# Routing of the first experts inside the planned front, and the state-space block of the back stage by tiles of 128 tokens

## The chip, the cores and the metric

The kernel runs on the eight cores of one Trainium2 chip. Each core takes 8 of the 64 batches and runs the same program on its own data; there is no traffic between cores. The time is the device time of the slowest core, in microseconds (us). Each core has TensorE (matrix products, into PSUM), VectorE, ScalarE, GpSimd and SyncE; in the profile they are PE (PEld: its weight loads), DVE, ACT, POOL and SP.

## The reference

Six residual blocks over x (64 batches of 64 tokens, 128 features), with a context of 128 rows for each batch:

```python
x = x + xattn0(layernorm(x), ctx)          # one head, biased query and key, softmax over 128 context rows
x = x + rglru(layernorm(x))                # 3 layers: causal conv of 4 taps, two gates, gated scan, output product, rms norm
x = x + experts0(layernorm(x))             # 8 experts; each takes its 16 best tokens of every batch, SiLU-gated
x = x + xattn1(ctx, ctx, layernorm(x))     # 16 heads of 8 features, masked softmax
x = x + state_space(layernorm(x))          # product to 2x256 channels, conv of 4 taps, SiLU, two 256x256 products, scan, gate, product
x = x + experts1(x)                        # 8 experts over all tokens, top-2 weights, own affine layernorm for each, GELU
```

In `experts0` the logits are `layernorm(x) @ router`, the affinities their softmax over the experts; for each batch and expert the 16 tokens of highest affinity are gathered, put through the expert and added back with their affinity. The state-space block is

```python
xp, gate = split(layernorm(x) @ W_in + b_in)
xc = silu(causal_conv(xp) + conv_b)
u  = (xc @ W_c + b_c) * sigmoid(xc @ W_d + b_d)
h  = h * exp(-softplus(log_delta)) + u * B ; y = sum(h * A)      # a scan over the 64 tokens of a batch
x  = x + (y * sigmoid(gate)) @ W_out + b_out
```

## The kernel before

A core has 512 tokens: four tiles of 128 tokens, which make two halves of 256. Nearly everything is float32. The program is three blocks with a barrier between them: `stage_front`, `stage_experts0` and `stage_back`. At the start of a block the semaphores of the block before are given back, which GpSimd does.

`stage_front` holds the first attention (steps `a_...`) and the three recurrent layers, by halves. The order of the steps on every engine is that of one list, `front_order()`: tasks with an engine, a length and needs go through a list scheduler, `plan`, whose priorities are the length of the way to the end plus the numbers of `EARLIER_FRONT`. TensorE is given warmers (`keep_warm`, a product of an identity into a bank that nobody reads) wherever the list leaves it idle, up to the last transposition. Loads: SP issues half 0 of x, both halves of the transposed context `ctxT`, the context, and then weights; ScalarE's queue issues the first part of the weight pack, then half 1 of x. Behind the list ScalarE computes three small decay rates and copies two folded weights.

`stage_experts0` is in fixed order: layer norm of both halves, transposition, router products, softmax (the affinities), transposition of the affinities, the 16 best by two rounds of max and replace, a count, transposition of the keys, a selection matrix, the gather as products with it (`L865`), copies of what was gathered, and then the eight experts, which keep TensorE busy. Before the keys TensorE runs six warmers, and three after them.

`stage_back` holds the second attention, the state-space block and the last experts, again from one planned list, `back_order()`, with `EARLIER`. Attention goes by 16 units (four heads' pairs of one batch): `energy`, `top`, `prob`, `probT`, `probT_copy`, `attend`; after every four units `rows` finishes one tile of 128 tokens. The state-space steps go by halves: `z`, `z_copy`, `d_out`, `d_add` (attention's output), `e_stats` to `e_x` (layer norm and transposition), `project`, `gates`, `conv`, `x_tanh`, `swish`, `drive`, `drive_c`, `d_tanh`, `gain`, `scan`, `e_out`, `e_add`, and then `f_stats` to `f_x`, the experts' input. The reciprocal roots of `e_` and `f_` are on GpSimd, which also subtracts the rounded weights of the experts (`w1_lo`). One pair of PSUM banks, `bank_xd` and `bank_pc`, serves both halves one after the other. The experts go half by half, eight for each, in pairs of `up` and `down` products with GELU between them; their banks are those of attention.

## Time and profile before

| what | value |
|---|---|
| time, median of 3 runs | 232.42 us (231.34 to 232.82) |
| profiled execution, its own time | 230.35 us |
| its span on core 7, the slowest | 228.5 us (the others 226.4 to 227.1) |
| PE, PEld, DVE, ACT, POOL busy | 90%, 70%, 58%, 54%, 15% of the span |
| first attention and layers | about 0 to 65.6 us |
| first experts | about 65.9 to 105.6 us |
| second attention, state-space block, last experts | about 105.9 to 225 us |

The span runs from the first to the last instruction of the slowest core; the profiled time has a little more around it. A busy share is an average over stages with different limits, and warmers count as busy. All rows below are of core 7 unless their line says otherwise; times in them are us from the start of the span.

### The profile page before, as it was taken

Reading aid. Unit: us, or ns where it says so; the run is one execution under the profiler, and the core shown is the slowest. Engines: PE = TensorE matmul, PEld = TensorE weight load, DVE = VectorE, ACT = ScalarE, POOL = GpSimd, SP = SyncE. Lnnn points to the kernel's source line nnn. Section 1 sums busy time; section 2 is a strip of 40 time slices with the busy share of each in tenths; the row PEclk is TensorE's granted clock in tenths of the full one; section 3 lists DMA queues with packets and bytes.
Section 4 is the critical chain, followed back from the end, with each engine's and each line's share of the span. In section 5 each row is a group of like instructions: output and inputs, shape, how many; then the busy total and the mean of one; then the engine's idle time right before and its main releaser. Section 6 shows DMA issues by size and latency. Waiting matters only on the chain.

```text
span 228.5 us, 4096 instructions; the slowest of 8 cores (226.4 to 228.5 us)
## 1 busy us (share of the span) xinstructions
PE 205.3 (90%) x1473; PEld 160.1 (70%) x1473; DVE 132.5 (58%) x413; ACT 123.2 (54%) x340; POOL 34.7 (15%) x78
## 2 busy tenths in 40 slices
PE   5599979798759899997999999999999999999992
PEld 2154535345326399984798989786899999999992
DVE  1338877856674637227647487957794752636311
ACT  2362774947655133325798468930774367554650
POOL 4030000000010398000019521002300010000000
PEclk9999999999985799999999999999999999999999
DMA  5999999910000000000000000000000000000000
GB/s 84 296 313 338 338 333 330 321 80 3 0 0 0 1 3 1 0 3 1 0 3 0 3 0 3 0 3 0 3 0 3 0 0 3 24 0 3 0 0 26
DMA packets 2924, 14.40 MB, mean 63 GB/s; under 512 B 325, under 2 KB 1621, under 8 KB 2136
## 3 DMA queue, kind: packets, MB, share of 16 engines
q1 hardware_dynamic: 2488, 13.87, 18.9%
q10 hardware_dynamic: 416, 0.26, 0.6%
q8 instruction: 12, 0.20, 0.3%
q14 instruction: 8, 0.07, 0.1%
HBM read 13.87 MB, written 0.26 MB: 62 GB/s over the span
## 4 chain that ended last, share of the span: by engine, by line
PE 44%; ACT 6%; DVE 2%; issue 1%; DVEq 0%; ACTq 0%
PE d_bk L1496 13%; PE d_bk L1375 5%; PE d_bk L268 4%; PE d_bk L1481 4%; PE d_bk L1433 3%; PE d_bk L1483 3%; PE d_bk L1482 3%; ACT d_prob L1533 2%; PE d_bk L1362 2%; PE d_bk L1353 2%; ACT d_h L1591 1%; ACT c_qd L1525 1%; PE d_bk L1446 1%; PE d_bk L1411 1%; PE d_bk L1347 1%
## 5 line engine op out<-in xcount | busy, mean ns | idle before, releaser
L268 PE MATMUL a_bk<-c_ident_b 128*128 128x512 bf16 x137 | 34.9, 393 | 2.4 <-POOL c_ident_b L629 2.4
L1591 ACT ACTIVATE d_h<-d_bk,c_w 128x256 f32<-128x256 f32 x64 | 25.1, 476 | 17.2 <-PE d_bk L1483 17.2
L1496 PE MATMUL d_bk<-c_w,d_h 128*128 128x128 f32 x256 | 30.1, 275 | 0.0
L1496 PEld LDWEIGHTS d_bk<-c_w,d_h 128*128 128x128 f32 x256 | 29.6, 192 | 0.2
L268 PEld LDWEIGHTS a_bk<-c_ident_b 128*128 128x128 bf16 x137 | 13.6, 101 | 16.7 <-POOL c_ident_b L629 2.4
L1481 PE MATMUL d_bk<-d_fT_hi,c_w_hi 128*128 128x256 f32 x64 | 19.4, 304 | 0.9 <-ACT d_h L1591 0.9
L1533 ACT ACTIVATE d_prob<-d_bk,d_negtop 128x128 f32<-128x128 f32 x64 | 17.9, 383 | 4.0 <-DVE d_negtop L1658 4.0
L1483 PE MATMUL d_bk<-d_fT_hi,d_w_lo 128*128 128x256 f32 x64 | 18.0, 281 | 0.0
L1482 PE MATMUL d_bk<-d_fT_lo,c_w_hi 128*128 128x256 f32 x64 | 17.9, 280 | 0.0
L268 PE MATMUL d_bk<-c_ident_b 128*128 128x512 bf16 x60 | 16.6, 379 | 0.8 <-PEq L766 0.8
L1375 PEld LDWEIGHTS d_bk<-c_v,d_probT 128*128 128x128 f32 x128 | 15.8, 191 | 1.0 <-DVE d_probT L1664 0.4
L1375 PE MATMUL d_bk<-c_v,d_probT 128*128 128x18 f32 x128 | 15.8, 257 | 0.1
L1762 DVE SCALAR_TENSOR_TENSOR c_x<-d_bk,d_comb,c_x 128x128 f32<-128x128 f32 x32 | 9.7, 346 | 9.8 <-PE d_bk L1496 9.7
L1658 DVE TENSOR_REDUCE d_negtop<-d_bk 128x4 f32<-128x512 f32 x16 | 10.4, 685 | 5.6 <-PE d_bk L1353 5.5
L1481 PEld LDWEIGHTS d_bk<-d_fT_hi,c_w_hi 128*128 128x128 f32 x64 | 12.1, 189 | 2.1 <-issue 1.8
L1077 DVE TENSOR_TENSOR c_h<-c_silu,c_u 128x512 f32<-128x512 f32 x8 | 5.5, 686 | 12.0 <-PE c_u L892 11.1
L1482 PEld LDWEIGHTS d_bk<-d_fT_lo,c_w_hi 128*128 128x128 f32 x64 | 12.1, 189 | 0.0
L1483 PEld LDWEIGHTS d_bk<-d_fT_hi,d_w_lo 128*128 128x128 f32 x64 | 12.0, 188 | 0.0
L1620 POOL TENSOR_TENSOR d_w_lo<-c_w,c_w_hi 128x512 fp32r<-128x512 f32 x8 | 9.8, 1268 | 12.6 <-DVE c_qd L1654 12.6
L1721 DVE CAST d_fT_hi<-d_fT_e 128x256 fp32r<-128x256 f32 x16 | 4.6, 290 | 10.4 <-ACT d_fT_e L1576 10.2
L1362 PE MATMUL d_bk<-c_ident,d_prob 128*128 128x128 f32 x64 | 9.8, 278 | 0.0
L892 PE MATMUL c_g<-c_xe,c_gate 128*128 128x128 f32 x64 | 8.5, 276 | 0.9 <-DVE c_xe L1042 0.9
(292 smaller groups left out, 411.3 us busy)
## 6 DMA issues: line engine op xcount, KB each, us to landing
c_w<-ffn_w SPq DMA_DIRECT2D x2, 2048.0 KB, 19.5
c_gate<-ffn_gate SPq DMA_DIRECT2D x1, 2048.0 KB, 27.9
c_up<-ffn_up SPq DMA_DIRECT2D x1, 2048.0 KB, 33.9
c_down<-ffn_down SPq DMA_DIRECT2D x1, 2048.0 KB, 39.3
c_w<-pack SPq DMA_DIRECT2D x1, 1223.0 KB, 11.2
c_w<-pack SPq DMA_DIRECT2D x1, 594.0 KB, 10.4
c_ctx_t<-ctxT SPq DMA_DIRECT2D x2, 256.0 KB, 7.0
c_ctx_n<-ctx SPq DMA_DIRECT2D x1, 512.0 KB, 8.5
```

The costliest lines, as they stand in the source:

```text
L268: nc.tensor.matmul(bank[:].rearrange("p (i k) -> p i k", k=P), eye, eye.unsqueeze(1).broadcast_to([P, 4, P]), start=True, stop=True)
L1362: last = nc.tensor.transpose(bank_e[k % 4][:, i * P:(i + 1) * P], prob[:, k % 2, i, :], chip.ident[:])
L1375: last = nc.tensor.matmul(bank_o[:, cols:cols + 2 * VW], probT[:, k % 2, i * P:(i + 1) * P], chip.v[:, b, h0:h0 + 2, :].rearrange("p h f - ...
L1481: nc.tensor.matmul(bank, chip.w1_hi[:, e, inner], fT_hi[:, i % 2, :], start=True, stop=False)
L1482: nc.tensor.matmul(bank, chip.w1_hi[:, e, inner], fT_lo[:, i % 2, :], start=False, stop=False)
L1483: last = nc.tensor.matmul(bank, w1_lo[:, e, inner], fT_hi[:, i % 2, :], start=False, stop=True)
L1496: last = nc.tensor.matmul(bank_y[i % 2][:, t * D:(t + 1) * D], h[:, i % 2, m, t * P:(t + 1) * P], chip.w2[:, e * M + m, :], start=(m == 0) ...
L1533: last = nc.scalar.activation(prob[:, k % 2, i, :], bank_e[k % 4][:, i * KV:(i + 1) * KV], ACT.Exp, bias=negtop[:, k, i:i + 1])
L1591: nc.scalar.activation(h[:, i % 2, m, :], pair(bank_h[m // 2])[:, m % 2, :], ACT.Gelu, bias=chip.weight("b1")[:, e * M + m:e * M + m + 1]) ...
L1620: nc.gpsimd.tensor_tensor(w1_lo[:, k, :], chip.w1[:, k, :], chip.w1_hi[:, k, :].bitcast(F32), ALU.subtract).then_inc(w1_ready, 1)
L1658: nc.vector.tensor_reduce(negtop[:, k, :], bank_e[k % 4][:].rearrange("p (i k) -> p i k", k=KV), AX_X, ALU.max, negate=True).then_inc(negt ...
L1762: last = nc.vector.scalar_tensor_tensor(row, bank_y[i % 2][:, t * D:(t + 1) * D], comb_w[:, u, at:at + 1], row, ALU.mult, ALU.add)
```

## The change

In `stage_front`:

- SP loads both halves of x first, then half 1 of `ctxT`; ScalarE's queue loads half 0 of `ctxT` in place of x's half 1.
- The query's bias product moves from ahead of the list to behind the first scaling.
- Layer norm, transposition, router products and softmax of the first experts become steps `c_...` of the list, by halves. Decay rates and folded weights become steps too, of low priority. Warmers end at the last router product. `EARLIER_FRONT` has other numbers.
- ScalarE loads the SiLU table at the end of this block in place of the next one.

In `stage_experts0`: the block begins with the transposition of the affinities; ten warmers in place of six ahead of the keys; selection, gather and copies by halves; five warmers at the end.

In `stage_back`: the state-space steps go by tiles of 128 tokens. Both channels of a tile lie beside each other, so that `x_tanh`, `swish`, `gain`, `scan` and the gating are one instruction for both. `z` and `d_out` use `bank_xd` too, so a tile's `z` waits for the `d_tanh` of the tile before, and its `xp_bias` for the `e_add` of the tile before. `EARLIER` has other numbers, and warmers may start with the block.

```diff
@@ front_order
     for u in range(HALVES):
         add("zT", u, "PE", 0.3, ("norm", u, LAYERS - 1))
         add("add", u, "DVE", 0.42, ("zT", u))
+        add("c_stats", u, "DVE", 0.74, ("add", u))
+        add("c_rstd", u, "ACT", 0.6, ("c_stats", u))
+        add("c_norm", u, "DVE", 0.55, ("c_rstd", u))
+        add("c_x", u, "PE", 0.4, ("c_norm", u))
+        add("c_xT", u, "ACT", COPY, ("c_x", u))
+        add("c_logits", u, "PE", 0.55, ("c_xT", u))
+        add("c_top", u, "DVE", 0.4, ("c_logits", u))
+        add("c_raise", u, "ACT", 0.22, ("c_top", u))
+        add("c_aff", u, "DVE", 0.6, ("c_raise", u))
     add("fold_w", 0, "PE", 0.9, ("gate1", 0, 2))
+    add("folded", 0, "ACT", 0.5, ("fold_w", 0))
+    add("deltas", 0, "ACT", 0.7, ("gate1", 0, 2))
...
-    last = order.index(("zT", HALVES - 1))
+    last = order.index(("c_logits", HALVES - 1))
@@ stage_front, sync and scalar
-            sp.dma_start(chip.x[:, 0:TPH, :], xr[:, 0:TPH, :]).then_inc(chip.x_in[0], 16)
             for u in both:
-                sp.dma_start(chip.ctx_t[:, u * KW:(u + 1) * KW], a["ctxT"][:, u * KW:(u + 1) * KW]).then_inc(chip.ctxT_in[u], 16)
+                sp.dma_start(chip.x[:, TPH * u:TPH * u + TPH, :], xr[:, TPH * u:TPH * u + TPH, :]).then_inc(chip.x_in[u], 16)
+            sp.dma_start(chip.ctx_t[:, KW:2 * KW], a["ctxT"][:, KW:2 * KW]).then_inc(chip.ctxT_in[1], 16)
...
-            act.dma_start(chip.x[:, TPH:2 * TPH, :], xr[:, TPH:2 * TPH, :]).then_inc(chip.x_in[1], 16)
+            act.dma_start(chip.ctx_t[:, 0:KW], a["ctxT"][:, 0:KW]).then_inc(chip.ctxT_in[0], 16)
...
+            act.preload_act_table_set("silu_and_others")
@@ stage_experts0, tensor
-            pe.wait_ge(aff_ready, 1)
-            pe.wait_ge(const, 4)
-            nc.tensor.transpose(bank_x[0][:, 0:P], aff_w[:], chip.ident[:]).then_inc(affT_ps, 1)
+            pe.wait_ge(const, 3)
+            nc.tensor.transpose(bank_x[0][:, 0:P], chip.aff[:], chip.ident[:]).then_inc(affT_ps, 1)
...
-            for _ in range(6):
+            for _ in range(10):
                 keep_warm(nc, chip, bank_y[1])
             pe.wait_ge(key_ready, 1)
...
-            pe.wait_ge(sel_ready, 1)
-            for t in range(TILES):
+            for u in range(HALVES):
+                pe.wait_ge(sel_ready, u + 1)
+                for t in tiles_of(u):
...
+            for _ in range(TAIL_WARMERS):
+                keep_warm(nc, chip, bank_y[1])
@@ stage_experts0, vector
-            nc.vector.tensor_tensor(sel[:], keyT[:].unsqueeze(2).broadcast_to([P, TE, CAP]),
-                                    slot[:].unsqueeze(1).broadcast_to([P, TE, CAP]), ALU.is_equal).then_inc(sel_ready, 1)
-            dve.wait_ge(xe_ps, 2)
-            nc.vector.tensor_copy(slots_of(1), moved(1)).then_inc(xe_sd, 1)
+            for u in range(HALVES):
+                part = slice(u * TPH * E0, (u + 1) * TPH * E0)
+                nc.vector.tensor_tensor(sel[:, part, :], keyT[:, part].unsqueeze(2).broadcast_to([P, TPH * E0, CAP]),
+                                        slot[:].unsqueeze(1).broadcast_to([P, TPH * E0, CAP]), ALU.is_equal).then_inc(sel_ready, 1)
+            for u in range(HALVES):
+                dve.wait_ge(xe_ps[1], u + 1)
+                nc.vector.tensor_copy(slots_of(1, u), moved(1, u)).then_inc(xe_sd, 1)
@@ back_order (the steps by tiles; those by halves fall away)
+    for t in range(TILES):
+        past = lambda what: (what, t - 1) if t else None
+        add("z", t, "PE", 0.12, ("rows", t), ("q_copy", 1), past("d_tanh"))
+        add("z_copy", t, "ACT", 0.27, ("z", t))
+        add("d_out", t, "PE", 0.24, ("z_copy", t))
...
+        add("xp_bias", t, "PE", 0.12, past("e_add") or ("z", 0))
+        add("project", t, "PE", 0.47, ("e_xT", t), ("xp_bias", t))
...
+        add("gain", t, "DVE", 0.4, ("d_tanh", t), ("drive_c", t))
+        add("o_bias", t, "PE", 0.06, ("gain", t))
+        add("scan", t, "DVE", 0.66, ("gain", t))
+        add("gated", t, "DVE", 0.38, ("scan", t))
...
+        add("f_x", u, "PE", 0.27, ("f_norm", TPH * u), ("f_norm", TPH * u + 1), ("rows", TILES - 1), other("b2_add"))
@@ stage_back, tensor
                 elif what == "z":
-                    pe.wait_ge(z_ready, TPH * (u + 1))
+                    pe.wait_ge(z_ready, k + 1)
                     pe.wait_ge(q_sb[1], 1)
-                    if u:
-                        pe.wait_ge(d_added[0], 1)
...
+                    if k:
+                        pe.wait_ge(sd_ready, k)
+                    nc.tensor.transpose(bank_xd[:, 0:P], chip.z[:, k, :, :, :].rearrange("p a h f -> p (a h f)"),
+                                        chip.ident[:]).then_inc(z_ps, 1)
```

## Rows read from the trace of the kernel before

**Rows 1.** Cores: span and mean granted TensorE clock.
```profile
core 0: 226.4 us, clock 0.985
core 7: 228.5 us, clock 0.975
```

**Rows 2.** Stretches: length, then busy PE, PEld, DVE, ACT, POOL; clock; DMA.
```profile
20.00:65.50 45.50, 38.77 (x171) 19.65 (x169) 33.10 (x83) 29.63 (x87) 0.00 (x0) 1.00 0.59 198
...
190.40:224.50 34.10, 33.05 (x279) 31.93 (x277) 13.43 (x51) 19.80 (x51) 0.00 (x0) 1.00 0.02 6
```

**Rows 3.** Stretches, warmers (line 268) alone: PE, PEld, clock, DMA.
```profile
132.00:153.30 21.30, 1.89 (x5) 0.59 (x6) 1.00 0.01 2
153.30:162.30 9.00, 7.18 (x28) 2.73 (x28) 1.00 0.01 2
```

**Rows 4.** Timeline of DVE, first 14 us: start, length, instruction, idle before.
```profile
8.84 0.48 DVE L184 BATCH_NORM_STATS2 c_stats<-c_x 128x6 f32<-128x128 f32 x2 [3.13 <-DMA c_x<-x]
...
13.42 0.42 DVE L688 TENSOR_REDUCE a_top<-a_bk 128x2 f32<-128x256 f32 x1 [2.55 <-PE a_bk L480]
```

**Rows 5.** The same on core 1.
```profile
11.61 0.42 DVE L688 TENSOR_REDUCE a_top<-a_bk 128x2 f32<-128x256 f32 x1 [4.20 <-PE a_bk L480]
```

**Rows 6.** Timeline of DVE, POOL, PE and ACT, 65 to 80 us.
```profile
65.88 0.49 DVE L184 BATCH_NORM_STATS2 c_stats<-c_x 128x6 f32<-128x128 f32 x2 [0.31 <-PEq L367]
...
67.32 0.09 POOL L968 MEMSET c_fresh<- 32x2 f32 x1
...
67.96 1.40 PE L836 MATMUL c_x<-c_ident,c_xn 128*128 128x128 f32 x4 [2.86 <-DVE c_xn L205]
...
71.03 0.19 DVE L1022 TENSOR_REDUCE c_top<-c_g 128x4 f32<-128x32 f32 x1 [2.09 <-PE c_g L841]
...
71.73 1.28 ACT L934 ACT_TABLE_LOAD   x1
...
72.18 0.19 DVE L1027 TENSOR_TENSOR c_aff<-c_raised,c_share 128x32 f32<-128x32 f32 x1
...
73.41 2.72 PE L268 MATMUL c_y<-c_ident_b 128*128 128x512 bf16 x6
...
75.95 0.28 DVE L1036 TENSOR_TENSOR c_key<-c_count,c_chosen 32x128 f32<-32x128 f32 x1
...
76.29 0.48 PE L857 MATMUL c_x<-c_ident,c_key 128*128 128x128 f32 x1 [0.16 <-DVE c_key L1036]
...
79.85 1.13 PE L892 MATMUL c_g<-c_xe,c_gate 128*128 128x128 f32 x8 [0.91 <-DVE c_xe L1042]
```

**Rows 7.** Stretches of 1 us around the half clock, columns as in rows 2.
```profile
67.00:68.00 1.00, 0.04 (x1) 0.04 (x1) 0.87 (x6) 0.74 (x4) 0.41 (x4) 0.57 0.00 0
...
77.00:78.00 1.00, 1.00 (x7) 0.37 (x7) 0.69 (x1) 0.00 (x0) 0.20 (x1) 0.81 0.00 0
```

**Rows 8.** Timeline of DVE, end of the first experts.
```profile
104.67 0.88 DVE L1083 TENSOR_TENSOR c_x<-c_x 128x256 f32<-128x256 f32 x2 [0.31 <-PE c_x L919]
```

**Rows 9.** Timeline of DVE and PE: tile rows, first and last steps by halves.
```profile
122.21 0.93 DVE L1674 TENSOR_TENSOR c_z<-d_bk,d_share 64x64 f32<-64x64 f32 x4
...
132.27 0.38 PE L1384 MATMUL d_bk<-c_ident,c_z 128*128 128x128 f32 x2
...
151.65 0.75 DVE L1701 SCALAR_TENSOR_TENSOR d_sd<-d_sd,d_bk 128x256 f32<-128x256 f32 x2 [1.48 <-PE d_bk L1433]
...
160.38 0.38 PE L1315 MATMUL d_bk<-c_ident,d_xi 128*128 128x128 f32 x2
...
163.85 1.02 PE L1411 MATMUL d_bk<-d_zT,c_w 128*128 128x256 f32 x4
...
190.41 0.38 PE L1315 MATMUL d_bk<-c_ident,d_xi 128*128 128x128 f32 x2
```

**Rows 10.** Costliest groups by shape: busy, mean ns of one.
```profile
L1762 DVE SCALAR_TENSOR_TENSOR c_x<-d_bk,d_comb,c_x 128x128 f32<-128x128 f32 x32 | 9.7, 346 | 9.8 <-PE d_bk L1496 9.7
...
L1687 DVE SCALAR_TENSOR_TENSOR d_xc<-d_xp,c_w,d_xc 128x252 f32<-128x252 f32 x2 | 1.0, 480 | 0.1
```

More of the change, by code:

```diff
@@ L497, in _ @@
                     last.then_inc(o_ps[u], 1)
+                elif what == "c_x":
+                    pe.wait_ge(xn_ready["c_"][u], 1)
+                    for t in range(TPH):
+                        last = nc.tensor.transpose(bank_xq[u][:, t * P:(t + 1) * P], chip.xn[:, TPH * u + t, :], chip.ident[:])
+                    last.then_inc(cT_ps[u], 1)
+                elif what == "c_logits":
+                    pe.wait_ge(cT_sb[u], 1)
+                    for t in range(TPH):
+                        last = nc.tensor.matmul(logits_of(u)[:, t, :], hT[:, u * HALF + t * P:u * HALF + (t + 1) * P],
+                                                chip.weight("router0"), start=True, stop=True)
+                    last.then_inc(logits[u], 1)
                 elif what == "in":
@@ L753, in _ @@
                     rows = chip.x[:, TPH * u:TPH * u + TPH, :]
-                    nc.vector.tensor_tensor(rows, bank_c[u].rearrange("p (t d) -> p t d", d=D), rows, ALU.add)
+                    steps.done(nc.vector.tensor_tensor(rows, bank_c[u].rearrange("p (t d) -> p t d", d=D), rows, ALU.add))
+TAIL_WARMERS = 5
 def stage_experts0(chip):
@@ L1431, in _ @@
[L1431 removed]
+                    pe.wait_ge(xs_ready, k + 1)
+                    if what == "drive":
+                        pe.wait_ge(gate_sb, k + 1)
+                    bank, w, done = (bank_xd, "w_dT", d_ps) if what == "drive" else (bank_pc, "w_cT", c_ps)
+                    for i in range(C):
                         for f in range(C):
[L1433 to L1434 removed]
+                            last = nc.tensor.matmul(tile_pair(bank)[:, f, :], chip.weight(w)[:, i * CH + f * P:i * CH + (f + 1) * P],
+                                                    xc[:, k, i, :], start=(bank is bank_xd and i == 0 and f == 0),
@@ L1697, in _ @@
+                    nc.vector.scalar_tensor_tensor(all_of(xc, k), all_of(xg, k), 1.0, all_of(xc, k), ALU.add, ALU.mult).then_inc(xs_ready, 1)
                 elif what == "gain":
[L1698 to L1702 removed]
@@ L1703, in _ @@
-                    last.then_inc(gained[u], 1)
-                elif what == "scan" and rest[0] == 0:
-                    dve.wait_ge(gained[u], 1)
-                    for c in range(C):
-                        last = nc.vector.tensor_tensor_scan(y[:, u, c, :], chip.keep[:, c, :], sd[:, u, c, :], 0.0, ALU.mult, ALU.add)
-                    steps.done(last)
-                    dve.wait_ge(gate_sb[u], 1)
-                    nc.vector.scalar_tensor_tensor(y[:, u, 0, :], gate[:, u, 0, :], 1.0, y[:, u, 0, :], ALU.add, ALU.mult).then_inc(y_ready[u], 1)
-                elif what == "scan":
-                    nc.vector.scalar_tensor_tensor(y[:, u, 1, :], gate[:, u, 1, :], 1.0, y[:, u, 1, :], ALU.add, ALU.mult).then_inc(y_ready[u], 1)
+                    dve.wait_ge(c_ps, k + 1)
```

515 lines of the change are left out of this document (236 added, 279 removed).

## The prediction

> **What bounds the kernel now.** I read the cores first: all eight finish within 2.1 us, and core 7, the slowest, sets the time [rows 1]. The page says TensorE is busy for 90% of the span, but that is an average over three stages with different limits, so the reading went on by stretches. In the front's three recurrent layers ScalarE is busy 29.6 of 45.5 us [rows 2]: a dependency chain with room beside it, not a full engine. In the last stage's second half of experts TensorE idles for only 1.05 of 34.1 us [rows 2]: there only TensorE work counts. What looks full before it isn't: of the 9 us from 153.3 to 162.3, 28 instructions are warmers, matmuls of an identity that nobody reads [rows 3]. At some 0.215 us each (0.453 at the lower clock: six in 2.72 [rows 6]) they fill 6 us in which the experts wait for half 0 of the state-space block. So there are three places to look: the first 14 us (DMA), the boundary between front and first expert stage (65 to 80), and the time until the last stage's experts start.
>
> The profiled execution took 230.35 us, 228.5 of them its span, 1.85 around it. That is 2.07 below the median of 232.42; I add that back at the end.
>
> **Part 1, the loads: -2.6 us.** On core 7 the statistics of x's half 1 wait 3.13 us for its DMA, issued second on ScalarE's queue [rows 4]. The scaling of half 0 is queued behind them on VectorE, so query, scores and their maximum come late, the maximum at 13.42 [rows 4]. On core 1 x came early enough, and the maximum still comes at 11.61, after 4.20 us of idling for TensorE [rows 5]: there the key projection of half 1, ahead of the query's in TensorE's order, holds it until ctxT's half 1 has come. So x costs the slowest core 13.42 - 11.61 = 1.8; the new order may take 0 to 2.0 off the second limit, since both halves of x now come before ctxT's half 1 on SP. I take 0.8: 2.6 in all. Ends: 1.0, if half 0 of ctxT, now second on ScalarE's queue, comes as late as x did there; 3.8. SP's later loads (context, weights, mask) keep the bytes ahead of them. The bias product of the query, moved behind the first scaling, still precedes its user by several steps: nothing. The rate exponentials and the folded weights, now inside ScalarE's order, find 15.9 us of idle time there [rows 2]: nothing, at most the 0.7 that they hold up the layer work behind them.
>
> The Trainium skill ("DMA: Bandwidth & Descriptors", section "Issuing engines are not separate DMA queues") says that transfers from several engines run on the same 16 DMA engines and interleave, whichever engine issued them, so that another queue saves issue time only. By that rule what x gains, ctxT's half 0 loses, and the part gives its low end. The 3.13 us on core 7 beside none on core 1 [rows 4, 5] show that the order of landing does vary under it.
>
> **Part 2, the routing inside the planned block: +1.4 us.** Now: the last residual add ends at 65.57, 0.31 ahead of the next block's first statistics; affinities are ready at 72.37, 6.8 later, with TensorE idle for 2.86 us in between [rows 6] and its clock at half, 1.2 GHz, from about 67.1 to 77.4 [rows 7]; on all eight cores it falls at this place. After: half 0's routing lies beside half 1's last steps. Half 1's own chain saves the 0.31, the 0.7 of half 0's statistics (0.49 and their aggregation) ahead of its own, and, with two transpositions and four logit products at full rate in place of four and eight at half, some 0.8 of the 3.07 from the first transposition to the maximum [rows 6], an estimate. Affinities come at 70.5, 1.85 earlier. But the transposition that uses them is now the first instruction of the next block, and it waits for GpSimd's constants. Those are complete at 67.41, 1.85 us after that add [rows 6], and were covered by five microseconds of routing. Now that cover is gone: 70.5 + 1.85 = 72.35, no earlier than behind the affinities' 72.37 now. The gain is eaten by a wait that was free. Behind it on TensorE are the router bias, the warmers and the transposition of the keys; VectorE waits too. The SiLU table (1.28 us [rows 6]), moved ahead of the boundary, ends at about 71.1: if the boundary waits for it, 0.6 more.
>
> From the logits to that transposition TensorE has nothing, since warmers are cut there: 1.34 from the maximum to the affinities and 1.85 to the constants, 3.2 us, longer than the 2.86 after which the clock fell everywhere. So I expect the fall again. Then ten warmers in place of six take 4.53 in place of 2.72 us: keys that are ready at 76.23 are transposed at some 77.95 in place of 76.29, +1.65. The selection, gather and copies by halves overlap, 76.29 to 79.85 now [rows 6]: -0.25. Sum +1.4. Ends: -1.1, if the clock stays up (ten warmers then take 2.16 and are done ahead of the keys, transposition and gather run at full rate), and +2.9, if the boundary waits for the table and the half clock reaches into the first expert's products: on core 7 it lasted 9.4 us after TensorE's restart at 67.96 [rows 6, 7], which would now end at some 81.8.
>
> **Part 3, five warmers at the end of the first experts: +0.5 us.** The stage ends with two residual adds of 0.44 us, the second of which starts as the last product lands [rows 8]. Five warmers behind that product take 1.08, so TensorE is done 0.5 to 0.6 after the add, and the block boundary waits for every engine. The clock is full there already, so nothing comes back. Ends 0 and 0.7.
>
> **Part 4, state-space by tiles: -4.1 and -0.7 us.** Now half 0's block goes from the transposed context rows at 132.27 to the gain at 151.65 (19.4 us, beside attention) and on to the experts' transposition at 160.38 (8.7 us, alone) [rows 9]; the experts start 2 us behind that. Tile 0's rows are ready at 123.14 [rows 9], nine microseconds before half 0 could start. A tile costs less than a half but more than half of one: vector instructions with 128 columns take 0.346 us where 252 take 0.480 [rows 10], 0.72 of it; TensorE's take half. At 0.67 the first part is 12.9 us: tile 0 is at its gain at 136.1. Tile 1 can't overlap it freely, since both use the same two PSUM banks: its first step waits for tile 0's tanh, at about 135. It is at its gain at 148; the vector work for the same tokens is 1.44 times as long in all, and the reciprocal roots queue on GpSimd between the weight subtractions, for which I add 2.5: 150.5 to 151. The tail, 0.6 of 8.7, is 5.2: transposition at 156.3 where 160.38 was, -4.1. Ends: -6.6 without that extra; +1.0 at 0.85 in place of 0.67 (123.1 + 15.5 + 16.5 + 6.2 = 161.4).
>
> The rest, from there to 224.5, is TensorE's: its work is the same, as 128 columns cost half of 256. Tile 2's first products move into time that warmers fill now: -0.7 (0 to -1.5). What is late next is half 1. Now its projection starts at 163.85, and its expert input is transposed at 190.41 [rows 9], 30.0 us after half 0's, with some 2 us to spare. Two tiles one after the other at 0.67 take 2 x 0.67 x 26.6 = 35.6, from a start about 6 us earlier relative to half 0's transposition: 29.6. No stall.
>
> Sum: -2.6 + 1.4 + 0.5 - 4.1 - 0.7 = -5.5; 230.35 - 5.5 = 224.85, with 2.07: 226.9.
>
> **Rivals.**
> *The clock stays up at the boundary* (POOL's constants or the gap shorter than I think): part 2 gives -1.1, so 224.4. Against it: the fall on eight of eight cores after a shorter gap.
> *The loads gain nothing but on the late core* (the rule above): part 1 gives 1.0: 228.5.
> *Tiles queue up on the two banks*: tile 1 reaches the experts when half 0 did, 160.4, because each short step waits for a place in three full queues; -2.6 + 1.4 + 0.5 - 0.6 = -1.3: 231.1. For it: TensorE has few warmers, and so little room, ahead of 153.3 (five in 21.3 us [rows 3]). Against: the last 9 us are nearly empty.
> *Half 1's tiles come late, slower than before*: the place is the change from half 0's to half 1's experts. At 0.85 of a half's time per tile, two take 45.2, and half 1's input comes 45.2 - 2.5 = 42.7 us after half 0's in place of 30.0. Less 2 to spare TensorE stands for 10.7: -5.5 + 10.7 = +5.2: 237.6. It outweighs the gains from 0.76 per tile on. Against: in the experts VectorE and ScalarE have time, and tile 2 starts ahead of them.
>
> **How the numbers follow.** Forecast 0.46; clock stays up 0.19; loads 0.13; banks 0.14; half 1 late 0.08. A measurement here can tell about 1%, 2.3 us, from no change: faster is below 230.1, slower above 234.7. The first three cases are faster (0.78; a few of their runs may end nearer, a few of the fourth's below the line), the fourth within, the fifth slower: 0.77, 0.15, 0.08. The range 221.5 to 231.5 holds the first four with the bounds of part 4 (-6.6 beside the front's 3.8 gives the lower end) and leaves out the fifth and the tails.
>
> **What would show it.** Part 1: no DMA wait of over 1 us ahead of the second statistics on the slowest core, and the scores' maximum at 10 to 11.5. Part 2: the transposition of affinities ends its idle time on GpSimd, not VectorE; a clock of 0.5 behind it; warmers still running when the keys are ready. Part 3: the last stage's first statistics 0.8 us or more after the adds. Part 4: fewer than 20 warmers between attention and the first up product, and some 33 us (37.2 now) from tile 0's finished rows to the experts' first transposition. I am wrong above all if TensorE idles between the two halves of experts.

## The result: slower, and where the time went

The changed kernel took 237.06 us (median of all five runs) where the kernel before took 232.82. The ratio is 1.0153, 95% interval 1.0093 to 1.0214. Run once more beside other kernels it took 234.40 us where before took 231.32, ratio 1.0107 (1.0029 to 1.0186). The forecast was 226.9. The ratios leave out slow executions, in which one die is over 1% longer than the other at a lower clock or the time is over 1.5% above the kernel's fastest, so that the first rests on 237.53 and 234.66 alone, and for three kernels below (all_tiles, best10, halves_new), of whose 15 executions 13 show two or more cores at a mean clock of 0.93 or less, none is used.

The profiled execution after took 237.53. Its cores, to be read against [rows 1]:

```profile
core 1: 230.4 us, clock 0.988
...
core 5: 235.8 us, clock 0.959
```

The cores now lie 5.4 us apart, and the clock tells them apart: the order of the instructions is the same on every core, so what only core 5 shows and core 1 doesn't isn't made by the order alone. So I compared the kernels by stage, on every core, by the same marks: first expert product, the last stage's first statistics, the experts' transposition, the first up product, VectorE's last instruction. In us, the slowest core of each, and beside it what cores of full clock show, that is, cores on which the granted clock is 1.00 (2.4 GHz) all through the stretch:

| stretch | before, core 7 | after, core 5 | change | on cores of full clock |
|---|---|---|---|---|
| start to first expert product | 79.85 | 77.41 | -2.44 | -1.2 (medians 78.1 and 76.9) |
| first experts | 26.00 | 28.94 | +2.94 | +0.71 |
| last stage to experts' transposition | 54.53 | 59.19 | +4.66 | +1.60 |
| to first up product | 1.96 | 6.25 | +4.29 | +4.29 |
| to the end | 62.76 | 60.92 | -1.84 | -1.83 |
| sum | 225.10 | 232.71 | +7.61 | +3.6 |

In the first experts no core of this execution kept the full clock; the +0.71 is that of front_only and after_again below. On core 5 the 4.66 hold 1.46 ahead of tile 0's rows and 1.6 ahead of tile 3's that cores of full clock don't show.

*The loads.* VectorE's statistics of half 1 and the scores' maximum, on the slowest core and on the core whose x came last (start, length, instruction, idle time before it); compare [rows 4, 5]:

```profile
5.51 0.49 DVE L185 BATCH_NORM_STATS2 c_stats<-c_x 128x6 f32<-128x128 f32 x2 [0.88 <-DMA c_x<-x]
...
11.52 0.42 DVE L726 TENSOR_REDUCE a_top<-a_bk 128x2 f32<-128x256 f32 x1 [3.97 <-PE a_bk L486]
```

```profile
8.20 0.49 DVE L185 BATCH_NORM_STATS2 c_stats<-c_x 128x6 f32<-128x128 f32 x2 [3.13 <-DMA c_x<-x]
...
13.59 0.42 DVE L726 TENSOR_REDUCE a_top<-a_bk 128x2 f32<-128x256 f32 x1 [3.35 <-PE a_bk L486]
```

A late core is still there, with the same 3.13 us; it is only another one, core 6.

*The boundary*, core 5, compare [rows 6]:

```profile
66.07 0.17 DVE L711 TENSOR_TENSOR c_aff<-a_raised,a_c_share 128x16 f32<-128x16 f32 x1
...
68.67 0.09 POOL L979 MEMSET c_fresh<- 32x2 f32 x1
68.81 0.48 PE L865 MATMUL c_x<-c_ident,c_aff 128*128 128x128 f32 x1 [3.85 <-POOL c_fresh L979]
...
69.79 4.43 PE L256 MATMUL c_y<-c_ident_b 128*128 128x512 bf16 x10
...
72.34 0.28 DVE L1035 TENSOR_TENSOR c_key<-c_count,c_chosen 32x128 f32<-32x128 f32 x1
...
74.01 0.42 PE L874 MATMUL c_x<-c_ident,c_key 128*128 128x128 f32 x1
...
77.41 0.79 PE L911 MATMUL c_g<-c_xe,c_gate 128*128 128x128 f32 x5 [0.64 <-DVE c_xe L1044]
```

The affinities are done 6.1 us earlier than on core 7 before, the first expert product only 2.4: 2.6 us pass from the affinities to their transposition, whose idle time GpSimd's constants end, and 1.4 go into warmers behind which the finished keys stand.

*The end of the first experts*, compare [rows 8] and the first row of [rows 6]:

```profile
104.47 0.95 DVE L1085 TENSOR_TENSOR c_x<-c_x 128x256 f32<-128x256 f32 x2 [0.31 <-PE c_x L938]
104.80 1.25 PE L256 MATMUL c_y<-c_ident_b 128*128 128x512 bf16 x5
...
106.35 0.49 DVE L185 BATCH_NORM_STATS2 c_stats<-c_x 128x6 f32<-128x128 f32 x2 [0.94 <-PEq L807]
```

*The start of the last experts*, TensorE and then VectorE on core 5; compare the 160.38 of [rows 9], after which the first up product came at 162.34:

```profile
165.54 0.38 PE L1325 MATMUL d_bk<-c_ident,d_xi 128*128 128x128 f32 x2
165.76 1.67 PE L256 MATMUL d_bk<-c_ident_b 128*128 128x512 bf16 x7
...
167.63 3.40 PE L256 MATMUL d_bk<-c_ident_b 128*128 128x512 bf16 x15
170.87 1.05 PE L1430 MATMUL d_bk<-d_xc,c_w 128*128 128x128 f32 x8
...
171.79 0.36 PE L1474 MATMUL d_bk<-d_fT_hi,c_w_hi 128*128 128x256 f32 x1
```

```profile
165.55 1.11 DVE L1685 SCALAR_TENSOR_TENSOR d_xc<-d_xp,c_w,d_xc 128x126 f32<-128x126 f32 x3
...
166.96 1.11 DVE L1685 SCALAR_TENSOR_TENSOR d_xc<-d_xp,c_w,d_xc 128x126 f32<-128x126 f32 x3
167.99 0.28 DVE L1714 CAST d_fT_hi<-d_fT_e 128x256 fp32r<-128x256 f32 x1
168.19 0.17 DVE L1723 TENSOR_TENSOR d_logit<-d_bk,c_rb 128x16 f32<-128x16 f32 x1
...
170.43 0.42 DVE L1718 TENSOR_TENSOR d_fT_lo<-d_fT_e,d_fT_hi 128x256 fp32r<-128x256 f32 x1
```

These two fences hold the largest single loss. The scaled expert input is on VectorE's queue behind tile 2's convolution (until 168.0), its low part behind the whole of the router's choice (168.19 to 170.1) and tile 2's gating, and the first up product on TensorE's behind tile 2's step product. TensorE has nothing: 22 warmers in five microseconds.

### The profile page after: what moved, and what is told of

It is laid out like the page before. It is cut to its first block, busy times and chain, and to the rows that moved or that the text cites. A ratio compares the mean times of both kernels' runs of the same rounds, so it can differ in the third digit from the quotient of the medians.

```text
span 235.8 us, 4333 instructions; the slowest of 8 cores (230.4 to 235.8 us)
## 1 busy us (share of the span) xinstructions
PE 216.1 (92%) x1555; PEld 169.6 (72%) x1555; DVE 142.8 (61%) x444; ACT 127.1 (54%) x356; POOL 38.5 (16%) x94
## 4 chain that ended last, share of the span: by engine, by line
PE 42%; DVE 8%; POOL 1%; issue 1%; ACT 1%; DVEq 0%; ACTq 0%
PE d_bk L1489 12%; PE d_bk L256 6%; PE d_bk L1430 4%; PE d_bk L1474 3%; PE d_bk L1476 3%; PE d_bk L1475 3%; PE d_bk L1385 3%; PE d_bk L1363 2%; DVE d_xc L1685 2%; PE d_bk L1372 2%; DVE d_negtop L1656 1%; DVE c_z L1672 1%; DVE d_xc L1682 1%; ACT d_h L1584 1%; DVE c_x L1647 1%
## 5 line engine op out<-in xcount | busy, mean ns | idle before, releaser
L256 PE MATMUL a_bk<-c_ident_b 128*128 128x512 bf16 x140 | 37.2, 397 | 2.4 <-POOL c_ident_b L654 2.4
L256 PE MATMUL d_bk<-c_ident_b 128*128 128x512 bf16 x75 | 19.7, 385 | 0.3 <-PEq L807 0.3
L256 PEld LDWEIGHTS d_bk<-c_ident_b 128*128 128x128 bf16 x75 | 7.2, 101 | 6.3 <-issue 1.0
L1430 PE MATMUL d_bk<-d_xc,c_w 128*128 128x128 f32 x64 | 9.9, 304 | 1.2 <-DVE d_xc L1693 1.2
L1430 PEld LDWEIGHTS d_bk<-d_xc,c_w 128*128 128x128 f32 x64 | 9.1, 218 | 2.3 <-DVE d_xc L1693 2.2
```

The source lines that it names most:

```text
L256: nc.tensor.matmul(bank[:].rearrange("p (i k) -> p i k", k=P), eye, eye.unsqueeze(1).broadcast_to([P, 4, P]), start=True, stop=True)
L1430: last = nc.tensor.matmul(tile_pair(bank)[:, f, :], chip.weight(w)[:, i * CH + f * P:i * CH + (f + 1) * P], xc[:, k, i, :], start=(bank is ...
```

## The experiments

Theory A: the loss is made in the last stage, by the order in which the tiles' instructions stand on the in-order engines. Theory B: it is TensorE's clock, which falls to half (1.2 GHz) or in part where it did not before. C, D, E and F are told where they are tested. "As before" means the same lines as in the kernel before.

**One part alone: front_only and back_only.**

```
front_only: front, first experts of after;  last stage as before
back_only:  front, first experts as before; last stage of after
```

> The changed front and first experts (with the five warmers at its end), ahead of the last stage by halves as it was. Theory A (the loss is made in the last stage, by the order of the tiles' instructions): this kernel keeps the front's gain of 0.7 to 2.4 us up to the first expert product, pays 0.5 for the end warmers, and is 0 to 2 us faster than before, 230.5 to 232.5 us; the first up product comes 56.5 us behind the last stage's first statistics, as before. Theory B (the loss is TensorE's clock, which the denser front pulls down to 0.81 to 0.94 in the first experts): the granted clock is below 1.00 between 87 and 102 us on all eight cores here too, the first experts take 27.5 to 29 us in place of 26.0, and the kernel is 1 to 3 us slower than before.

> The front and the first experts as they were, and the last stage's state-space block by tiles. Theory A (order of the tiles' instructions): first up product 62.4 us behind the stage's first statistics on a core whose clock stays up, 5.9 later than before, and 1.8 of it won back in the expert phase, so about 4 us slower than before: 236 to 237 us. Theory B (clock): the first experts run at 1.00 as before, only the clock's part in the last stage is left, at most 1 to 2 us slower than before, 233 to 234.5 us.

Ratios to before: 0.9975 (0.9931 to 1.0018) and 1.0104 (1.0050 to 1.0158). The loss is the last stage's. In back_only the first experts take 26.0 as before and the first up product comes 62.4 behind the stage's start on cores of full clock (56.5 before), so A's 5.9 is there to the tenth. Its total, 234.07, is lower than A's 236 to 237 and lies in B's range; the marks decide for A, the total doesn't. In front_only the first experts take 26.7 on all cores and the clock doesn't fall there. Why its total gains nearly nothing isn't settled. The profiled execution was its longest of ten (234.94); there the first expert product comes at 75.6 to 77.2 on seven cores and at 80.34 on the eighth, core 5, which also loses 3.1 us in the last stage, where its clock falls to half. In seven of the other nine executions the longest core has a mean clock of 0.968 to 0.974, and most others are near 0.98 or 0.99; so such a fall, more than a late load, may be what takes the gain.

**The changed kernel itself: after_again.** No edit.

> The changed kernel itself once more, beside the next three. Theory A (order, port and gaps in the last stage): 6.0 us more up to the first up product and 1.8 less behind it on a core whose clock stays up, as in every execution so far; 233.5 to 235 us where before takes 231. Theory B (the fall of the clock to 0.81 to 0.94 in the first experts belongs to the change): it shows again between 87 and 102 us on all eight cores, the first experts take 27.5 to 29 us, and the total is 236 to 238; if it was that execution's own, they take 26.7.

Measured: 26.7 on all eight cores, the whole last stage as in the table's right column. First experts of the profiled execution after, core 5, and of this one, core 4 (length, then busy PE, PEld, DVE, ACT, POOL; clock; DMA):

```profile
87.00:102.00 15.00, 14.97 (x113) 14.75 (x111) 4.47 (x9) 3.77 (x9) 1.12 (x2) 0.81 0.01 1
```

```profile
87.00:102.00 15.00, 14.29 (x131) 13.73 (x131) 4.97 (x9) 5.42 (x12) 1.45 (x3) 1.00 0.00 1
```

So the lower clock in these 15 us (0.81 to 0.84 on cores 4 to 7, 0.94 on cores 0 to 3) belonged to that execution. It showed on all eight cores where before showed 1.00, and it would have made a convincing wrong cause: 2.2 of the 7.6 us. Theory B falls for this stretch.

**The order at the first up product: first_up.**

```
-EARLIER = ({... "probT": -58, "up": -65, "x_e": -56, "x_hi": -116, "x_lo": -62, "z": 87},
+EARLIER = ({... "probT": -58, "z": 87},
```

> The changed kernel with four entries of the last stage's priority table taken out (scaling of the expert input, its high part, its low part and the up product of half 0, all pushed back by 56 to 116 in the changed kernel); nothing ahead of the experts' transposition moves. Theory A: the 6.25 us between the experts' transposition and the first up product shrink by 2.5 to 3.5 us, as the low part no longer stands behind the convolution of tile 2 and its gating, and the product no longer behind tile 2's step product; half 1's input then comes some 1 us later relative to that, so the kernel ends 1.5 to 3 us earlier than the changed kernel, at 234 to 235.5 us. Theory B (clock): the same time as the changed kernel, 237, since the clock lost nothing in that stretch.

Ratio 1.0072 (1.0026 to 1.0117), 233.02 us. From transposition to first up product 3.42 in place of 6.25; the experts take 62.1 in place of 60.9, since what was ahead of them now lies between them. Core 1, VectorE, then TensorE:

```profile
161.69 0.42 DVE L1718 TENSOR_TENSOR d_fT_lo<-d_fT_e,d_fT_hi 128x256 fp32r<-128x256 f32 x1
...
162.69 0.17 DVE L1723 TENSOR_TENSOR d_logit<-d_bk,c_rb 128x16 f32<-128x16 f32 x1
```

```profile
158.83 0.38 PE L1325 MATMUL d_bk<-c_ident,d_xi 128*128 128x128 f32 x2
...
162.25 0.36 PE L1474 MATMUL d_bk<-d_fT_hi,c_w_hi 128*128 128x256 f32 x1
```

The low part now precedes the router's choice. Nothing else changed ahead of it, so 2.8 us of the loss were priorities, net 1.7 at the end of the stage on cores of full clock. The total is too close to the changed kernel's to show it.

**GpSimd beside tile 0: w1_early.** In the execution after, GpSimd's weight subtractions and VectorE's steps of tile 0, core 5:

```profile
129.21 1.26 POOL L1613 TENSOR_TENSOR d_w_lo<-c_w,c_w_hi 128x512 fp32r<-128x512 f32 x1
...
131.76 2.51 POOL L1613 TENSOR_TENSOR d_w_lo<-c_w,c_w_hi 128x512 fp32r<-128x512 f32 x2
```

```profile
129.28 1.28 DVE L1642 TENSOR_SCALAR d_xi<-c_x,c_mv,d_rstd 128x128 f32<-128x128 f32 x1 [0.17 <-POOL d_rstd L1602]
130.47 1.27 DVE L1656 TENSOR_REDUCE d_negtop<-d_bk 128x4 f32<-128x512 f32 x2
131.84 1.28 DVE L1647 TENSOR_SCALAR c_x<-c_x,d_keep_x 128x128 f32<-128x128 f32 x1
133.16 1.19 DVE L1682 TENSOR_SCALAR d_xc<-d_xp,c_w 128x128 f32<-128x128 f32 x1
```

Three TENSOR_SCALARs (not four, as the expectation below has it) that take 0.34 elsewhere take 1.19 to 1.28, each ending with a subtraction; the two reductions from PSUM between them take their usual 0.64 each. The Trainium skill ("SBUF — State Buffer", section "Who interferes with whom") says that VectorE and GpSimd share one pair of SBUF ports, which the first to issue holds for its whole instruction, and names tensor_scalar in its two-port modes and instructions of two SBUF inputs among those that can contend for it. The trace agrees.

```
-add("w1_lo", e, "POOL", 1.25, ("spread", HB + 1), ...
+add("w1_lo", e, "POOL", 1.25, ("spread", 1), ...
-    pool.wait_ge(qd_dve, B // 2)
+    pool.wait_ge(qd_dve, HB // 2)
```

> The changed kernel with GpSimd's eight subtractions for the low part of the up weights released by half 0's query spreads in place of half 1's, some 8 us earlier, so that they are done before tile 0 begins. Theory C (VectorE's single-source instructions stand while GpSimd subtracts: four of tile 0's took 1.19 to 1.28 us in place of 0.34): all four take 0.34 to 0.35, tile 0 is 3 us earlier at its gating, tile 1's rows come 1.5 to 3 us earlier, and the experts' transposition 0.5 to 2 us earlier: 235 to 236.5 us. Rival: the length comes from something else in tile 0, the four stay above 1 us and the time stays at 237. A cost on the other side: the spreads of half 1 on VectorE, now beside the subtractions, might take longer than 0.64 each.

Ratio 1.0084 (1.0046 to 1.0122), 233.19 us. Core 2, GpSimd, then VectorE:

```profile
109.77 10.77 POOL L1613 TENSOR_TENSOR d_w_lo<-c_w,c_w_hi 128x512 fp32r<-128x512 f32 x8 [4.82 <-DVE c_qd L1652]
```

```profile
116.48 2.94 DVE L1652 TENSOR_TENSOR c_qd<-d_qT,c_own 128x512 f32<-128x512 f32 x2
...
125.70 0.35 DVE L1642 TENSOR_SCALAR d_xi<-c_x,c_mv,d_rstd 128x128 f32<-128x128 f32 x1 [0.17 <-POOL d_rstd L1602]
...
129.03 0.35 DVE L1682 TENSOR_SCALAR d_xc<-d_xp,c_w 128x128 f32<-128x128 f32 x1 [0.51 <-ACT d_xp L1544]
```

C holds: the three take 0.34 to 0.35, and the experts' transposition comes 55.0 in place of 56.1 behind the stage's start; tile 1's rows gain 1.4, just short of the 1.5 to 3 expected, and tile 0's gating 1.1 where 3 were expected. The feared cost is there as well: the two spreads of half 1, with both inputs in SBUF, take 2.94 in place of 1.29. It is hidden: tile 0's rows still come at 17.65.

**The whole order: tiles_new, tiles_tail0.** w1_early's edit, and a table found by a random search over the planner's own durations.

```
-EARLIER = ({"b2": 26, "down": -70, "e_x": 85, ...}, {"attend": 8, "conv": 116, ...})
+EARLIER = ({"attend": -31, "best": -29, "down": -131, "drive_c": 109, "energy": -116, "gate_tanh": -44,
+            "prob": -49, "probT": -63, "probT_copy": -36, "z": 18},
+           {"attend": 15, "e_out": -99, "energy": -16, "gates": 20, "q_copy": -49, "weightsT": 21,
+            "xp_bias": 130, "xp_copy": -74})
tiles_tail0, also:  -TAIL_WARMERS = 5   +TAIL_WARMERS = 0
```

> The changed kernel with GpSimd's weight subtractions released early and a new priority table for the last stage (18 entries); the same tiles, the same instructions. Theory A (the order of the tiles' instructions makes the loss, not the tiling): the first up product comes 55.5 to 57 us behind the stage's first statistics in place of 62.4, the expert phase takes 62 to 63, and the last stage ends 118 to 119.5 us behind its start where the halves take 119.3: 4 to 5 us less than the changed kernel, 232 to 233.5 us. Rival F (twice as many short steps on a full VectorE cost more than any order gives back): the first up product still comes at 59 or later and the total stays above 234.5.

> The last stage's new order with early subtractions on the changed kernel's front, and no warmers at the end of the first experts. Part 3 of the prediction prices those five at 0.5 us (0 to 0.7): the first experts take 26.0 in place of 26.7 and the kernel is 0.5 to 0.7 us faster than with them, 0.98 to 0.99 of before. Rival: without them the clock falls in the last stage's first 20 us, and the first tile's rows come at 18 to 19.2 us behind the stage's start in place of 17.65.

tiles_new: 228.98 us, ratio 0.9903 (0.9855 to 0.9951), the sign of the change turned round with the same tiles and the same instructions. First up product at 54.9, the stage 118.3 long; rival F falls. The totals of first_up, w1_early, no_const, front_new and tiles_new all came 1 to 3 us under the ranges expected of them, which counted from 237; the changed kernel itself, run again, took 234.4. tiles_tail0: 228.04 us, 0.9867 (0.9808 to 0.9925); the first experts take 26.31, so the end warmers cost 0.40 and 0.31 of the 0.71 is from the rest of that block. Tile 0's rows stay at 17.65: they bought nothing here. (With them, cores 0 and 5 of the first profile after had rows at 19.1, behind a fall of the clock; without them, cores 2 and 5 of all_tiles had the same.)

**The boundary: no_const.**

```
-            pe.wait_ge(const, 3)
             nc.tensor.transpose(bank_x[0][:, 0:P], chip.aff[:], chip.ident[:])...
```

> The changed kernel, but TensorE doesn't wait for GpSimd's constants ahead of the transposition of the affinities (it reads none of them; VectorE still waits for them ahead of the keys). Theory D (part 2 of the prediction: the constants hold the boundary): the transposition comes 2 to 2.7 us earlier, behind the affinities (66.1) and the boundary instead of 2.7 behind them, the keys are ready 1.5 to 2.5 us earlier, but the ten warmers, still at half clock and started earlier by as much, then end behind them: the first expert product 1 to 2 us earlier than in the changed kernel, total 235 to 236 us. Rival: the block boundary itself (the table load, the clearing of semaphores) holds every engine till then, and the gain is under 0.5 us.

Core 1:

```profile
67.00 0.45 PE L864 MATMUL c_x<-c_ident,c_aff 128*128 128x128 f32 x1 [2.27 <-PEq L366]
...
68.35 4.43 PE L256 MATMUL c_y<-c_ident_b 128*128 128x512 bf16 x10
...
70.49 0.28 DVE L1034 TENSOR_TENSOR c_key<-c_count,c_chosen 32x128 f32<-32x128 f32 x1
...
72.57 0.42 PE L873 MATMUL c_x<-c_ident,c_key 128*128 128x128 f32 x1
...
75.76 1.13 PE L910 MATMUL c_g<-c_xe,c_gate 128*128 128x128 f32 x8 [0.65 <-DVE c_xe L1043]
```

The constants cost 1.6 us ahead of the keys (less than the 2 to 2.7 expected; the block boundary, PEq, holds the transposition a microsecond longer than the affinities), and the first expert product comes at 75.7 in the median where the two executions of the changed kernel have 76.9 and 76.5. The keys now wait 1.8 us for the warmers. The total, 232.64 and ratio 1.0115 (1.0018 to 1.0211), is too wide to show it.

**The front's order: front_new.**

```
-for u, (x, c) in enumerate(((4.0, 5.6), (4.8, 6.8))):
+for u, (x, c) in enumerate(((4.4, 7.0), (7.0, 8.0))):
-EARLIER_FRONT = ({"a_probT_copy": 95, "a_q": 48, ...}, {"a2": -122, "ix": -161})
+EARLIER_FRONT = ({"a_q": 10}, {"gate0": -41, "lninv1": -15})
```

> The changed kernel with other arrival times for x and the transposed context in the front's planner (x's halves at 4.4 and 7.0, the context's at 7.0 and 8.0, near the latest that the traces show) and a priority table of three entries, so that the scaling of half 0 stands ahead of the statistics of half 1 on VectorE. Theory E (the slowest core's front is late because half 0's scaling is queued behind half 1's x, in the changed kernel as before): on the core whose x comes latest the scores' maximum comes at 12 to 12.7 in place of 13.5 to 14.6, the last affinities 1.5 to 3 us earlier, and the kernel ends 1 to 3 us earlier than the changed one: 234 to 236 us. Rival: the late core waits for the context, not for x, and nothing moves there: 237 us.

Ratio 1.0047 (1.0001 to 1.0093), 232.76 us. The maximum comes at 10.3 to 11.6 on all cores, but in this profile no x came later than 7.2, so the late core wasn't tested here; in all_tiles one came at 7.65 and its maximum at 11.51, in best10 at 7.78 and 11.40, where with the old order in tiles_new one at 7.64 gave 12.22 and in tiles_noconst one at 7.80 gave 14.03. E is supported, not settled. Late cores have their context late too: on the thirteen cores with a maximum later than 12.4, all with the old order, TensorE's first key product waited 0.7 to 2.3 us for it, 1.5 on core 7 before.

**Everything together: all_tiles, best10, halves_new.**

```
all_tiles:  no_const + front_new + tiles_new, 4 warmers ahead of the keys, none at the end
best10:     the same with 10 warmers ahead of the keys
halves_new: as best10, last stage by halves, EARLIER found for it by the same search:
+EARLIER = ({"attend": -17, "energy": -18, "weightsT": 155},
+           {"drive_c": -84, "energy": -17, "f_x": 21, "probT_copy": -152, "rows": -35, "xp_copy": -56})
```

> The three edits above together (no wait for the constants ahead of the affinities' transposition, the front's new order, the last stage's new order with early subtractions), with four warmers ahead of the keys in place of ten and none at the end of the first experts. If the causes add up, it gains 1 to 2, 1 to 3, 4 to 5 and 0.7 us on the changed kernel: 227 to 230 us, faster than both. If they don't (the slowest core is set by something else, such as the clock), 231 to 233.

> As all three edits together before, but with the changed kernel's ten warmers ahead of the keys and none at the end of the first experts; the last stage by tiles in its new order. If four warmers were too few (the half clock then reached into the first expert products on five of eight cores, 28 us in place of 26.3), ten bring the first experts back to 26.0 to 26.3 us, the first expert product comes at 74.5 to 76, and the total is 225.5 to 227.5 us. Rival: with the boundary 2 us shorter the clock falls later in the first experts whatever the warmers do, 27.5 to 29 us there, and the total is 228 to 230.

> The front and first experts of the changed kernel with the front's new order, no wait for the constants, ten warmers and none at the end, ahead of the last stage by halves as before, with a priority table found for it by the same search as the tiles' (9 entries). If tiling itself is worth something (part 4 of the prediction: 4.1 and 0.7), this kernel's last stage takes 118.5 to 119.3 us and the next kernel's, by tiles, at least 1 us less than that. Theory A (the order is what counts, tiling is worth little either way): both stages end within 1 us of each other, here at 118 to 119; total 227 to 229 us.

Medians 241.43, 239.42 and 242.78 us, of which the result's first paragraph says why no ratio is used; the one execution of each tiled kernel without such cores took 226.92 and 224.89, so whether the gains add up stays open. The profiles still answer the question of the warmers. Around the first expert products, core 1 of all_tiles (four) and of best10 (ten):

```profile
74.00:78.00 4.00, 3.36 (x18) 3.09 (x17) 0.50 (x2) 0.98 (x2) 3.70 (x5) 0.50 0.00 0
78.00:84.00 6.00, 6.00 (x47) 6.00 (x46) 1.87 (x4) 2.04 (x4) 5.81 (x10) 0.84 0.01 4
```

```profile
74.00:78.00 4.00, 3.35 (x39) 3.19 (x36) 1.32 (x4) 1.40 (x4) 3.83 (x4) 1.00 0.00 0
78.00:84.00 6.00, 6.00 (x56) 6.00 (x55) 2.97 (x8) 2.32 (x5) 5.66 (x9) 1.00 0.02 4
```

With four the half clock reaches into the first products, and the first experts take 28.0 to 28.7 on six of eight cores; with ten 26.3 on all eight. The warmers that hold up the keys also bring the clock back in time.

**Tiles against halves on one front: front_noconst, tiles_noconst, halves_noconst.** The changed front and first experts, without the wait for the constants and without end warmers; last stage as before, tiles_new's, and halves_new's.

> The changed front and first experts without the wait for the constants and without the five end warmers, ahead of the last stage by halves exactly as before. The front's part of the change with its two faults mended: on a typical core the first expert product at 75.5 where before has 78.1, first experts 26.3 (26.0 before), the last stage as before, 119.3: 1.5 to 2.5 us faster than before, 229 to 230 us. Rival: the core whose x and context come last keeps its 1.5 to 2.5 us and the slowest core gains nothing: 231.

> The same front and first experts, the last stage by tiles in its new order with early subtractions. The stage ends 118.3 us behind its start where the halves as before take 119.3, so 0.7 to 1.2 us faster than the kernel above: 228 to 229 us. If tiling were worth what part 4 of the prediction took (4.8), it would be 224 to 226.

> The same front and first experts, the last stage by halves in the order that the same search found for halves (9 entries). Theory A (the order counts, tiling little): 118.0 us for the stage on a core whose clock stays up, within 0.5 us of the tiles: 228 to 229 us. If tiles beat halves by themselves, this kernel is 1 us or more slower than the one above.

229.60, 227.48 and 228.76 us; ratios 0.9923 (0.9890 to 0.9955), 0.9834 (0.9794 to 0.9873), 0.9894 (0.9861 to 0.9927). On cores of full clock the stage takes 119.3, 118.3 and 118.0. So tiles are worth nothing against halves whose order the same search found, in the length of the stage; both end about a microsecond under the halves as before. That the tiles' total is lower all the same, 0.6% with intervals that just overlap, may lie in the clock: all eight cores of tiles_noconst take 118.3, while core 6 of halves_noconst takes 121.1, at a mean clock of 0.970. That is one profile each. The other executions point the same way: the longest core of halves_noconst is one of 0.970 or less in eight of ten, and in the four of tiles_noconst no core is below 0.977. Why the halves' clock falls more often isn't shown. tiles_noconst beats both kernels, by 1.7% the one before. Its experts' transposition and first up product, core 5, lie 2.0 us apart again:

```profile
156.73 0.38 PE L1324 MATMUL d_bk<-c_ident,d_xi 128*128 128x128 f32 x2
...
158.72 0.43 PE L1473 MATMUL d_bk<-d_fT_hi,c_w_hi 128*128 128x256 f32 x1
```

## Why the prediction was wrong

**The step that failed is part 4: "transposition at 156.3 where 160.38 was, -4.1", with the experts 2 us behind it.** On cores of full clock the transposition came 1.6 us later (against the stage's start) and the first up product 4.3 later again. Even in the searched order (tiles_new) it came only 1.6 earlier than the halves', not 4.1. Three terms were mis-sized or missing:

- The factor of 0.67 per tile. From tile 0's rows to its gain core 5 needed 16.4 us, 0.85 of a half's 19.4, where 12.9 was forecast. The tail from tile 1's gain to the transposition took 7.4 on core 1, again 0.85 of the half's 8.7, where 5.2 was forecast. The bound of 0.85, which gave +1.0, came nearest to the measured +1.6. Some 1.1 us is the port that GpSimd shares with VectorE (w1_early). I had seen the subtractions on GpSimd, but counted them as a queue for the reciprocal roots alone. The kernel before ran all eight of them beside instructions that read PSUM, so its trace shows no stall; moving tile 0 forward by nine microseconds put TENSOR_SCALARs there.
- The 2 us between transposition and first up product were taken as fixed. They were fixed by an order, and the diff replaced that order: its table pushes the four steps of the first up product back, among others. I priced "tile 2's first products move into time that warmers fill" as a gain of 0.7 and didn't ask in which place on which queue they would stand. It cost 4.3 and gave 1.8 back in the experts.
- The clock, which the sum left out. TensorE, waiting for VectorE's two convolutions of tile 1, idles ahead of its step product, and on three of the eight cores the granted clock then falls to half. Core 5, TensorE's row and stretches of the clock:

```profile
154.04 2.08 PE L1430 MATMUL d_bk<-d_xc,c_w 128*128 128x128 f32 x8 [0.63 <-DVE d_xc L1693]
```

```profile
153.00:154.00 1.00, 0.42 (x2) 0.00 (x0) 1.00 (x4) 0.56 (x3) 0.00 (x0) 1.00 0.00 0
154.00:155.00 1.00, 0.95 (x4) 0.96 (x5) 0.59 (x1) 1.00 (x6) 0.00 (x0) 0.51 0.02 8
155.00:157.00 2.00, 2.00 (x12) 2.00 (x11) 0.00 (x0) 1.70 (x7) 0.00 (x0) 0.50 0.00 0
```

Tile 3's rows come about 1.6 us late for it. Over the profiles with that order of attention (after, back_only, first_up, w1_early, no_const, front_new, after_again) the clock fell at this place on 17 of 56 cores, in the searched order on none of 40 (tiles_new, tiles_tail0, tiles_noconst, all_tiles, best10). The idle time there is 0.61 to 0.63 us on all 56 and 0.42 to 0.44 on all 40; no run varied it alone, so whether its length makes the difference stays open. An earlier fall, ahead of tile 0's rows, cost two of the 56 and two of the 40 some 1.5 us. The halves lose time like this too: 3.1 us in the last stage on one core of eight each in front_only and halves_noconst, none in before and front_noconst. One such core is enough to set the time.

The rivals. "Tiles queue up on the two banks" came nearest: tiles reached the experts 1.6 later where it had them on time. The banks had a part: on core 1 tile 1's rows were ready 30.3 us behind the stage's start, tile 0's tanh ended at 32.7, where the forecast had some 29, and tile 1's first product came at 32.8, right behind it. The port made 1.1 of that wait (w1_early); the rest is VectorE's queue, by the steps that stand in it, argued and not tested alone. "Half 1's tiles late", which gave 237.6 and so the measured time, is refuted in its place: the second half's transposition came 32.9 us behind the first half's, where that rival had 42.7, and first up product to end was 1.8 us shorter, not longer. The number fitted, the mechanism didn't.

**Part 1, -2.6: nothing on a like core.** Core 5, the slowest, waits 0.88 us and has its maximum at 11.52, at the edge of what was to show the part right, but by luck: another core had the late x this time, with the same 3.13 us, and its maximum came at 13.59 where core 7 before had 13.42. On the median core the maximum came 0 to 0.3 earlier (11.67 before; 11.66 after, 11.35 in front_only). The rival "loads gain only on the late core" was still too kind. The second limit, from which I took 0.8, I had misread. Core 1 before, TensorE:

```profile
2.44 4.45 PE L268 MATMUL a_bk<-c_ident_b 128*128 128x512 bf16 x10 [2.44 <-POOL c_ident_b L629]
6.68 1.75 PE L467 MATMUL a_bk<-c_ctx_t,c_w 128*128 128x512 f32 x2
```

From 2.44 to the scores at 10.90 TensorE isn't idle and no row waits for ctxT: ten warmers and the products behind them fill its queue, and earlier loads don't shorten that. The Trainium skill's rule behind that rival ("DMA: Bandwidth & Descriptors", section "Issuing engines are not separate DMA queues") is in keeping with the trace: x and context are late on the same core, 3.13 and 1.5 us on core 7 before, 3.13 and 1.0 on core 6 after, whichever queues they were issued on.

**Part 2, +1.4: the mechanisms right, a term missing.** All three named signs are there: idle time ended by GpSimd, clock 0.5 behind it, warmers still running as the keys were ready (1.4 us, 1.65 forecast). no_const shows the wait by taking it away: 2.6 us from affinities to transposition with it, 1.0 without. What I left out is the new order of the recurrent layers: from the scores' maximum to the end of the last residual add 49.8 us on core 5, 52.2 on core 1 before. With 1.9 that this core's maximum came earlier, affinities came at 66.2 and not 70.5, the constants had still less cover, and much of the gain that I hadn't seen was eaten by the wait that I had. Parts 1 and 2 together were to give -1.2; the median core shows -1.2, but by errors that cancel.

**Part 3, +0.5: 0.40** (tiles_tail0), and the idle time ahead of the last stage's statistics grew by 0.63.

**The rest of part 4, -0.7: +2.5** from the transposition on, which the term covered; from the first up product on -1.83. Warmers between attention and first up product: 34 in 161.2 to 171.8, where fewer than 20 were to show the step right. From tile 0's rows to the transposition 40.1 us on core 5, 38.5 on cores of full clock, not 33.

## What to carry to other kernels

When a change splits work into finer pieces, price the order with it: for the first instruction of the next full stage, list what stands ahead of it on each in-order queue after the change. Work moved earlier meets other neighbours; look at what each other engine does at the new place, and whether both want the same memory port, even if the trace of before shows no stall. And before a clock that differs between two traces is called the cause, run the same kernel again.

## What the runs showed of the hardware

- VectorE's 128x128 TENSOR_SCALAR from and to SBUF went from 0.34 to 1.28 us beside a 1.25 us GpSimd subtraction, a spread with two SBUF inputs from 0.64 to 1.47; reductions and copies from PSUM beside the same subtractions kept their 0.64 to 0.69.
- An idle time of 0.6 us on TensorE was followed by the half clock on 17 of 56 cores and not on the others with the same instructions. It cost 1.6 us each time.
